# A four-layer transformer chain on one core: bias copies moved from VectorE to ScalarE, and exponentials queued earlier, in the causal attention stage

## What was changed

There are five edits, four in stage C and one in the plan that joins the stages.

1. The copy of the bias (`mb`) goes from DVE to ACT; what waits for it now waits for ACT.
2. The job `exps`, which puts the first exponentials of a block into ACT's order, stands ahead of the raw scores of the block's first unit (before: behind them, right before the first `pv`), and it puts tiles 0, 1 and the pair 2 there (before: 0 and 1).
3. The lead of the exponentials over the `pv` jobs in ACT's order is 5 tiles throughout (before: 3 for tiles below 2, else 4).
4. The four normalising steps of a block's output on ACT (`norm`, two at a time) begin one `pv` job later.
5. A preparation for stage D (ACT rounds the small feed-forward weights, DVE subtracts) may begin at `pv` (3, 0) and (3, 4) in place of (6, 8) and (6, 12). Its later pieces still wait for row buffers to come free.

```diff
@@ stage_c, the order of jobs
     for i in range(1, NB):
         outputs = [("oT", i - 1)] + [("y", i - 1, c) for c in range(CH)]
+        order.append(("exps", i))
         for u, (k, n) in enumerate(units(i)):
             while made < len(raws) and made < wanted(consumed + n) and emit_raw():
                 pass
...
-            if u == 0:
-                order.append(("exps", i))
             emit_pv(i, k, n)
@@
     def raise_up(i, k):
-        while to_exp and to_exp[0] <= (i, k + (3 if k < 2 else 4)):
+        while to_exp and to_exp[0] <= (i, k + 5):
             act_order.append(("exp", *to_exp.pop(0)))
@@
         elif kind == "mb":
-            dve_order.append(("mb", i))
+            act_order.append(("mb", i))
...
         elif kind == "exps":
-            raise_up(i, -2 if i else 0)
+            raise_up(i, -2)
@@
-                later = [([], [])] + [([], [("norm", i, c), ("norm", i, c + 1)]) for c in (0, 2)]
+                later = [([], []), ([], [])] + [([], [("norm", i, c), ("norm", i, c + 1)]) for c in (0, 2)]
@@ scalar_engine
+            elif kind == "mb":
+                wait_for(act, 0, (M, name), *([(L, ("sub", i - 2, tiles(i - 2) - 1))] if i >= 2 else []))
+                nc.scalar.activation(mb[i % 2], bank_of(*name)[:, :], ACT.Identity).then_inc(*A.done(*name))
@@ vector_engine
-            elif kind == "mb":
-                wait_for(dve, 0, (M, name), *([(L, ("sub", i - 2, tiles(i - 2) - 1))] if i >= 2 else []))
-                nc.vector.tensor_copy(mb[i % 2], bank_of(*name)[:, :]).then_inc(*done)
@@ program
-        high_parts, low_parts = {("pv", 6, 8): 0}, {("pv", 6, 12): 0}
+        high_parts, low_parts = {("pv", 3, 0): 0}, {("pv", 3, 4): 0}
```

More of the change, by code:

```diff
@@ L1300, in stage_c @@
         elif kind == "mb":
-            uses[name] = (V, name)
+            uses[name] = (A, name)
         elif kind == "pv":
@@ L1372, in pool_engine @@
                 k = name[2]
-                wait_for(pool, 0, (V, ("mb", i)), copied(i, k), copied(i, k + (not alone(i, k))))
+                wait_for(pool, 0, (A, ("mb", i)), copied(i, k), copied(i, k + (not alone(i, k))))
                 if not alone(i, k):
@@ L1480, in vector_engine @@
                 both = home_of(place[i, k // 2])
-                wait_for(dve, 0, (V, ("mb", i)), copied(i, k), copied(i, k + 1))
+                wait_for(dve, 0, (A, ("mb", i)), copied(i, k), copied(i, k + 1))
                 nc.vector.tensor_tensor(both, both, mb[i % 2][:, None, :].broadcast_to([P, 2, BT]), ALU.add).then_inc(*done)
```

## The program it belongs to

```python
x = L0_attn_x                                            # (1, 4096, 512)
x = _layernorm(x + _L0_attn_ref(x, ...))                 # chunked linear attention   (stage A)
x = _layernorm(x + _L0_ffn_ref(x, ...))                  # gated fp8 feed-forward     (stage B)
x = _layernorm(x + _L1_attn_ref(x, ...))                 # causal softmax attention   (stage C)
x = _layernorm(x + _L1_ffn_ref(x, ...))                  # base, shared, routed parts (stage D)

def _L1_attn_ref(x, Wq, bq, Wk, bk, Wv, bv, Wo, bo):     # D = 512, HD = 128
    q = x @ Wq + bq
    k = x @ Wk + bk
    v = x @ Wv + bv
    scores = jnp.einsum('bqd,bkd->bqk', q, k) / jnp.sqrt(jnp.float32(hd))
    scores = jnp.where(causal, scores, -jnp.inf)
    weights = jax.nn.softmax(scores, axis=-1)
    return jnp.einsum('bqk,bkd->bqd', weights, v) @ Wo + bo
```

## Baseline

| what | value |
|---|---|
| median of 3 runs | 1527.26 us (1526.74 to 1528.24) |
| the profiled execution | 1527.26 us, span 1525.5 us |
| PE busy | 1443.3 us, 95% |
| PEld busy | 1051.8 us, 69% |
| DVE busy | 963.7 us, 63% |
| ACT busy | 776.4 us, 51% |
| POOL busy | 331.5 us, 22% |

### One profiled run, no edit

The page is one execution under the profiler, slowest core; times in us unless marked ns, Lnnn a source line. Parts: engine busy times, 40 slices in busy tenths (PEclk is TensorE's granted clock), DMA queues, the critical chain, the costliest instruction groups (busy, mean ns, idle before and its releaser), DMA issues. The chain is left out here.

```text
span 1525.5 us, 24871 instructions
## 1 busy us (share of the span) xinstructions
PE 1443.3 (95%) x10064; PEld 1051.8 (69%) x10064; DVE 963.7 (63%) x1848; ACT 776.4 (51%) x1098; POOL 331.5 (22%) x213
## 2 busy tenths in 40 slices
PE   8999999999999999899999999998778989999998
PEld 6677777777777775444554555556667878897886
DVE  3355555464646467888878777874566756676665
ACT  4443333333333335777877886854445555642333
POOL 0021211120211122000000000003646476740001
PEclk9999999999999999999999999999999999999999
DMA  7203031213130251001100110013200000030112
GB/s 269 81 27 109 28 109 32 105 55 89 48 108 1 87 187 42 14 7 50 56 28 28 56 38 19 1 42 115 64 28 29 11 19 1 1 111 29 56 56 83
DMA packets 48132, 88.39 MB, mean 58 GB/s; under 512 B 7201, under 2 KB 15009, under 8 KB 46610
## 3 DMA queue, kind: packets, MB, share of 16 engines
q1 hardware_dynamic: 48018, 86.80, 16.8%
HBM read 57.43 MB, written 29.36 MB: 57 GB/s over the span
## 5 line engine op out<-in xcount | busy, mean ns | idle before, releaser
L1004 PE MATMUL psum<-early,high 128*128 128x512 fp8e4 x1024 | 235.6, 382 | 6.9 <-DVE low_r L976 4.2
L1004 PEld LDWEIGHTS psum<-early,high 128*128 128x128 fp8e4 x1024 | 98.8, 99 | 127.4 <-issue 7.1
L411 POOL TENSOR_TENSOR rms<-ms,mhalf 128x16 f32<-128x16 f32 x30 | 87.8, 2928 | 343.0 <-DVE ms L474 343.0
L126 PE MATMUL psum<-Qh_r,Kh 128*128 128x512 f32 (+1 forms) x272 | 112.9, 415 | 10.5 <-ACT high L1403 5.4
L1011 PE MATMUL psum<-high,b_act 128*128 128x512 fp8e4 x512 | 115.4, 379 | 1.3 <-DVE Ql_r L981 0.8
L126 PE MATMUL psum<-early_r,high_r 128*128 128x512 f32 x256 | 106.8, 417 | 5.7 <-DVE early_r L437 5.7
L1477 DVE TENSOR_TENSOR c_gm<-psum,c_gm 128x512 f32<-128x512 f32 (+2 forms) x136 | 87.1, 640 | 31.1 <-PE psum L128 16.8
L127 PE MATMUL psum<-Ql_r,Kh 128*128 128x512 f32 (+1 forms) x272 | 105.6, 388 | 0.0
L128 PE MATMUL psum<-Qh_r,Kl 128*128 128x512 f32 (+1 forms) x272 | 105.4, 387 | 0.0
L128 PE MATMUL psum<-early_r,low_r 128*128 128x512 f32 x256 | 101.9, 398 | 0.0
L127 PE MATMUL psum<-early_r,high_r 128*128 128x512 f32 x256 | 101.4, 396 | 0.0
(11 more groups left out here) (277 smaller groups left out, 3446.4 us busy)
## 6 DMA issues: line engine op xcount, KB each, us to landing
low<-x_dram SPq DMA_DIRECT2D x9, 1024.0 KB, 5.6
wst<-in_L_ffn_w_gating SPq DMA_DIRECT2D x16, 512.0 KB, 4.5
xs<-in_L_attn_x SPq DMA_DIRECT2D x8, 1024.0 KB, 7.5
high<-x_dram SPq DMA_DIRECT2D x8, 1024.0 KB, 7.3
xt<-in_x_turned SPq DMA_DIRECT2D x7, 1024.0 KB, 4.8
x_dram<-xs SPq DMA_DIRECT2D x7, 1024.0 KB, 4.8
x_dram<-low SPq DMA_DIRECT2D x5, 1024.0 KB, 4.3
wst<-in_L_ffn_w_linear SPq DMA_DIRECT2D x16, 256.0 KB, 4.5
```

The source lines that it names most:

```text
L126: tensor.matmul(out, hi_w, hi_x, start=first, stop=False, skip_group_check=True)
L411: nc.gpsimd.tensor_tensor(rms_of(b, c), ms_of(b, c), const["mhalf"][:, 0:H], ALU.pow).then_inc(*done)
L1004: last = t.matmul(out[:, h, :], w8g[:, tile + k, (2 * m + h) * P:(2 * m + h + 1) * P], x8[:, u, k, :], start=k == 0, stop=k == DC - 1)
```

## Forecast, written ahead of the run

PE was taken to bound the attention stage, stopping at each block's start; 5.6 us off those waits plus a little over 2 us from faster matmuls made 8 us in all, giving 1519.5 us, range 1509 to 1529 us.

## Measured

Slower: a run takes 1.3% more time than it did.

The changed kernel takes 1548.6 us (median), against 1527.0 us before: a ratio of 1.0134, 95% interval 1.0107 to 1.0161, or about 20 us more. The median of the changed kernel counts in one run of 2898.6 us, which the ratio leaves out; the three others took 1545.1, 1546.3 and 1550.9 us.

The account below looks back on a forecast made before the run.

Parts of the forecast that it names:

- The step that gave the sign: Block starts on ACT: exponentials ahead of score copies and norms take about 0.5 us off the first exponential; faster, chance 0.66.
- case for a slower kernel: ACT, in order: early exponentials hold up score copies, 1.5 us per block against 0.5 us gained; 1534 us, slower chance 0.16.
- The gain at the first `pv`: Start of each attention block: PE's wait for an exponential shrinks 0.8 us in each of seven blocks, 5.6 us.
- The matmuls behind that wait: PE's pv matmuls after each block's first wait no longer run slow: a little over 2 us gained.
- The strongest other side: ACT, in order: exponentials queued before their additions finish delay score copies, PE waits for a PSUM bank; 1534 us, chance 0.16.
- The bias copy on ACT: Block start: moving the copy from DVE to ACT starts POOL's additions an estimated 0.5 to 1.3 us earlier.
- The other edits fill idle time, and I count them as nothing: Norms one job later and last-stage preparation moved: they fill idle time, counted as nothing.

## Afterwards

### Why the prediction was wrong

The change made the kernel 1.34% slower (1548.6 us), where 1519.5 us was forecast with a range up to 1529 us.

**The main cause.** Raising the lead of the exponentials over the `pv` jobs from 3 to 5 for the first two tiles of a block put one more exponential of a tile pair (two neighbouring key tiles) ahead of `oh`, the copy that ACT makes of the previous block's turned output. Each such exponential needs POOL's addition first, 2.35 us for a pair. `oh` came late (6.65 us after its input in one block, against 0.80 us before), DVE stood still at the subtraction `ol` that needs it (46.0 us in all, against 34.7 us), and the running maxima behind `ol`, the score copies behind those, and at last PE's next raw scores were all late. Over the seven blocks `oh` started 30.0 us after its input, against 4.5 us before. PE's waits for score copies rose from 10.3 to 33.6 us. With all edits kept and only `oh` put ahead of the exponentials and norms that the job before it queued, the kernel took 1531.0 us, within 0.3% of the kernel before. With only the lead put back it took 1531.7 us. With only the lead raised in the kernel before, it took 1542.4 us, 13.9 us more. So the lead is enough for most of the loss, and the way it works is mainly through `oh`. It is not the whole: these repaired kernels keep the bias copy on ACT, which alone brought the kernel before down to 1522.7 us, so 8 to 9 us of cost stay in them that no run took apart. The Trainium skill's page "PSUM — Partial Sum Buffer", section "Engine vs sequencer instructions", calls the queues of ScalarE, VectorE and GpSimd "strict FIFO"; the trace agrees, since ACT did not start `oh` in the 6.65 us in which its input lay ready.

**The step that gave the sign failed.** The prediction weighed the exponentials against the norms and score copies at the start of a block and its case for a slower kernel allowed 1.5 us a block for late score copies alone. It did not ask which other engine waits for ACT in that stretch. The row that answers it was there in the kernel before: DVE waited 34.7 us for `oh`, and the maxima that PE's next raw scores depend on are behind it in DVE's order. With the lead back, or with `oh` ahead, most of the time came back, although the exponentials still stood ahead of the score copies.

**The gain at the first `pv` came, and was worth nothing.** The prediction said that the wait of the first `pv` of a block would shrink by about 0.8 us in each of seven blocks. It shrank by more, from 18.3 to 7.8 us in all, 1.5 us a block. But with `oh` put ahead, and this shorter wait kept, the kernel was still no faster than before (1.0026): PE waited 25.0 us for score copies in place of 10.3 us. With the place of the first exponentials put back and the rest of the change kept, the first `pv` waited 17.4 us again and the score copies 21.5 us in place of 33.6 us, and the kernel took 1544.3 us, not more than with the short wait (1548.6 us). One block shows the exchange: before, PE waited there 2.79 us for a score copy and 2.83 us for the first `pv`. After, it waited 5.30 us for the same score copy, which stood on ACT behind exponentials, and these behind POOL's additions, and not at all for the `pv`. With the exponentials' place put back, the two waits were 3.00 and 2.83 us again. The wait had only moved from one job to the next.

**The matmuls behind that wait got faster, and others slower.** The prediction added a little over 2 us for `pv` matmuls that would no longer run slow after the wait. By the timelines, the first 16 matmuls from the first `pv` on took 19.4 us in place of 23.6 us, added up over the seven blocks. But the new waits have slow matmuls behind them too: after the wait of 4.67 us in block 2, 16 `pv` matmuls took 3.65 us, and the same ones 1.95 us before. Over the whole profile PE's busy time for the same matmuls rose by 8.5 us.

**The strongest other side was named in part.** The prediction's case for a slower kernel was that an exponential queued before its addition is done holds up the score copies behind it on ACT, for 1534 us and with a small chance. The in-order hold-up on ACT was right, and the wait of 5.30 us is of just this kind; but the operation whose delay cost most was `oh`, one engine further away, and the size was about three times what was allowed: about 20 us in place of 7 us.

**The bias copy on ACT was priced about right, for a reason that the trace does not bear out.** Alone, it gained 0.28% (1522.7 us against 1528.4 us beside it). The copy started 0.9 us earlier where DVE had been late, as forecast, but the first `pv` waited 18.0 us against 18.3 us, so the gain did not come by the path that was named. PE's idle time was not less; its busy time was, by 6.2 us for the same matmuls, and why is not shown.

**"The other edits fill idle time, and I count them as nothing" was wrong.** The norms, begun one job later, stood right ahead of `oh` in some blocks, a pair of them 1.5 us long; with the norms put back the kernel took 1543.6 us, 3 to 5 us less. The preparation for the last stage, moved into block 3, put a rounding copy of 0.58 us ahead of `oh` there, and its subtraction on DVE took 5.05 us against 2.80 us before. It held up the next maxima and with them a score copy, for which PE waited 3.07 us against 1.01 us before, in the block that lost most (37.1 to 46.0 us). With the norms put back, the same subtraction took only 1.00 us, so the two cannot be told apart; the preparation was not tried alone.

**What is left.** PE's waits for the first `pv`, for score copies and for `ol` rose together from 30.6 to 46.4 us. Over the whole profile, PE's idle time (span less busy time) rose by 14.3 us and its busy time by 8.5 us, which make up the 22.8 us between the two spans. The busy time fits with the granted clock, 0.85 to 0.87 between 1,050 and 1,200 us against 0.91 to 0.95 before, as PE was at its lower level of 1.2 GHz for longer; no run separated it from the waits.

### What to carry to other kernels

When an operation is queued earlier on an in-order engine, list every operation that it now stands ahead of, and look up who waits for each of those; the costliest may be a small one that another engine, not the bottleneck, stands still for. A row such as "DVE waited 34.7 us for `oh`" can mark a place with no slack even where PE's own row for `ol` is only 2.0 us. And a wait at the start of a block is worth its length only if the next job isn't paced by something else: here 10.5 us less of it gained nothing. When an edit undone brings time back, look whether an operation elsewhere changed its length with it, before all of that time is put down to the edit.

### What the runs showed of the hardware

A DVE subtraction with both operands in SBUF (128x472) took 0.71 to 1.00 us in four of these kernels, 2.80 us in the kernel before and 5.05 us in the changed one. In the slowest case it started 0.03 us after a POOL addition and ended just after it:

```profile
1161.07 4.57 POOL L1387 TENSOR_TENSOR high<-high,early 128x2048 f32<-128x2048 f32 x1
...
1161.10 5.05 DVE L1772 TENSOR_TENSOR early_r<-early,early_r 128x472 fp32r<-128x472 f32 x1
```

POOL ends at 1165.64 us and DVE at 1166.15 us, so 0.51 us of the 5.05 us lie behind POOL's end, and most of the 0.71 us that the operation takes at its shortest fits into them. The Trainium skill's page "SBUF — State Buffer", section "Terms", says that DVE and GpSimd arbitrate for a shared pair of ports by an exclusive lock held for the full instruction; this trace agrees, with 5.05 us beside POOL's addition against 0.71 us at the shortest. An operation of this kind that is moved to another place in DVE's order can so change its own length by 4 us.

PE fell to 1.2 GHz after waits of less than 3 us, but not after every one. In the kernel before, a stretch at granted clock 1.00 was followed by a wait of 2.78 us, and then 16 `pv` matmuls took 3.78 us at granted clock 0.50, against 1.95 us elsewhere. With the bias copy alone on ACT, a wait of 2.47 us at the same place was followed by 16 of them in 2.02 us, at 1.00. And slow matmuls behind a wait need not be the work of that wait:

```profile
1131.86 0.47 PE L1534 MATMUL psum<-early_r 128*128 128x512 f32 x1 [2.91 <-ACT early_r L1414]
...
1133.12 0.63 PE L127 MATMUL psum<-Ql_r,Kh 128*128 128x512 f32 x1
...
1136.26 3.75 PE L1542 MATMUL psum<-V,c_first_rows 128*128 128x129 f32 x16 [2.08 <-ACT c_first_rows L1427]
```

Here the 16 matmuls took 3.75 us after a wait of 2.08 us, but the matmuls ahead of that wait already took 0.63 us in place of 0.39 us: the clock had fallen after the wait of 2.91 us.
